# Moving the second expert batch's routing one round ahead, and reordering the joint between attention and cross-attention

**Profiler page.** One profiled execution on the slowest core, in us unless ns is written; L12 is line 12 of the kernel. 1 busy time (PEld: TensorE's weight loads), 2 busy tenths in 40 slices (PEclk: granted clock), 3 DMA queues, 4 the chain that ended last, 5 costly groups with the idle time before them and its releaser, 6 DMA issues. The chain is left out here.

```text
span 762.0 us, 14275 instructions
## 1 busy us (share of the span) xinstructions
PE 663.4 (87%) x5256; PEld 608.0 (80%) x5256; DVE 476.5 (63%) x1005; ACT 319.7 (42%) x704; POOL 232.0 (30%) x257
## 2 busy tenths in 40 slices
PE   5569798998989799998999989999888885988976
PEld 4447587777769799998999989999788875978876
DVE  3436375665725667786677767777778664555553
ACT  3215354545653344553454434544444334233240
POOL 8112333332541331312222121411424214232332
PEclk9759899999999999999999999999999997999998
DMA  7763556356200400000000000000000000000000
GB/s 242 208 186 112 165 159 193 99 181 165 70 4 1 138 1 1 16 15 0 0 0 18 10 0 0 0 0 0 1 1 1 1 1 1 29 1 29 9 18 29
DMA packets 25679, 40.11 MB, mean 53 GB/s; under 512 B 2336, under 2 KB 11424, under 8 KB 25632
## 3 DMA queue, kind: packets, MB, share of 16 engines
q1 hardware_dynamic: 25632, 39.49, 17.3%
HBM read 24.67 MB, written 14.68 MB: 52 GB/s over the span
## 5 line engine op out<-in xcount | busy, mean ns | idle before, releaser
L1904 PE MATMUL bank<-attn_hl,vg_hl 128*128 128x256 f32 x864 | 114.4, 294 | 13.9 <-POOL attn_hl L677 10.5
L1904 PEld LDWEIGHTS bank<-attn_hl,vg_hl 128*128 128x128 f32 x864 | 109.3, 201 | 15.1 <-POOL attn_hl L677 11.3
L1138 DVE TENSOR_REDUCE neg_max<-bank 128x2 f32<-128x512 f32 (+1 forms) x96 | 65.5, 691 | 79.5 <-PE bank L1623 52.1
L403 PE MATMUL bank<-slots_hl,whhT_hl 128*128 128x256 f32 x864 | 109.9, 284 | 0.0
L403 PEld LDWEIGHTS bank<-slots_hl,whhT_hl 128*128 128x128 f32 x864 | 104.5, 188 | 1.3 <-DVE vg_hl L1207 0.2
L760 ACT ACTIVATE pT<-bank 128x512 f32<-128x512 f32 x96 | 56.9, 597 | 61.7 <-PE bank L1636 46.2
L604 POOL TENSOR_SCALAR_AFFINE_SELECT pT<-pT 128x512 f32<-128x512 f32 x64 | 40.5, 636 | 116.1 <-ACT pT L760 116.1
L688 POOL TENSOR_TENSOR slots_hl<-slots,slots_hl 128x512 fp32r<-128x512 f32 x16 | 20.4, 1275 | 136.9 <-ACT slots_hl L724 136.9
L710 POOL TENSOR_TENSOR hid_hl<-hid,hid_hl 128x512 fp32r<-128x512 f32 x32 | 40.7, 1284 | 56.0 <-ACT hid_hl L724 56.0
L403 PE MATMUL bank<-x2T_hl,keys_hl 128*128 128x256 f32 x384 | 54.0, 298 | 0.0
L403 PEld LDWEIGHTS bank<-x2T_hl,keys_hl 128*128 128x128 f32 x384 | 51.1, 204 | 0.2
(11 more groups left out here) (187 smaller groups left out, 1353.5 us busy)
## 6 DMA issues: line engine op xcount, KB each, us to landing
q_rows<-q_hl SPq DMA_DIRECT2D x24, 256.0 KB
k_rows<-k_hl SPq DMA_DIRECT2D x24, 256.0 KB
q_op<-q_rows SPq DMA_DIRECT2D x32, 192.0 KB, 3.3
k_op<-k_rows SPq DMA_DIRECT2D x16, 384.0 KB, 5.1
xT_in<-in_xT_dram SPq DMA_DIRECT2D x4, 512.0 KB, 4.2
x_in<-in_x_dram SPq DMA_DIRECT2D x8, 256.0 KB, 6.6
c_in<-in_ctx_dram SPq DMA_DIRECT2D x8, 256.0 KB, 4.7
out_dram<-y_out SPq DMA_DIRECT2D x8, 256.0 KB, 2.1
```

The costliest lines, as they stand in the source:

```text
L403: mm = pe.matmul(dst, left(a), right(b), start=first and n == 0, stop=last and n == 2, skip_group_check=True)
L1138: dve.tensor_reduce(dst, src, AX.X, ALU.max, negate=True).then_inc(max_ok, 1)
L1904: mm = pe.matmul(halves(b)[:, m, :], vg_hl[:, j, v_part, 3 * t + r, q:q + P], attn_hl[:, j, at_part, t, :], start=n == 2 and a + m + t == ...
```

**Old kernel.**

| | before |
|---|---|
| median of the timed runs | 763.28 us |
| the profiled execution's own time | 763.76 us |
| its span | 762.0 us |
| PE busy | 663.4 us (87%) |
| DVE busy | 476.5 us (63%) |
| ACT busy | 319.7 us (42%) |
| POOL busy | 232.0 us (30%) |

**Task.**

```python
def reference(x, ctx, ...):
    x = layernorm(x + causal_attention(x, w_qkv, b_qkv, w_proj, b_proj))
    x = layernorm(x + cross(x, ctx, ...))
    return layernorm(x + experts(x, ...))

def cross(slots, P, ...):                 # per batch: slots (256, 256), P (256, 256)
    Pn = rmsnorm(P, input_norm_w)
    k, v = Pn @ Wk.T, Pn @ Wv.T
    for _ in range(3):
        q = rmsnorm(slots, slot_norm_w) @ Wq.T
        attn = softmax(q @ k.T * SCALE, axis=slots)      # over the slots
        attn = attn / (attn.sum(over context) + EPS)
        slots = gru_cell(attn @ v, slots, wih, whh, bih, bhh)
    return slots

def experts(x, expert_sel, keys, values, route_scale):
    p = sigmoid(x @ expert_sel.T)                        # (tokens, 16)
    index = top_k(p, 4); gate = p[index] / p[index].sum() * route_scale
    return sum_over_chosen(gate * (relu(x @ keys[e]) @ values[e]))
```

**Patch.** Three things are reordered; no arithmetic changes.

- Attention's tail: the scaling and softmax of the first cross unit (`scales`, `scale`, `soft`, `soft_sum`, `totals`, `weights`) come earlier, ahead of the last two context value groups of batch 1. The scale's broadcast goes to bank 2 instead of bank 1, and GpSimd takes the low part of the weights in the tail.
- Cross-attention: GpSimd takes the low part of the next pair's first weights before the two `rstd` of the pair's closing norms, instead of after them.
- Experts: `lT`, `route` and the exponential for the second batch are done at the end of the round before, `route` between the statistics and the normalization of the last output; `gT` stands early in the round. Round 0 has its own order: routing of its second batch after two gated groups, and the last pair's cross-attention norms spread later.

```diff
@@ -362,10 +362,10 @@
                       ("kT", 1): (0, vg_lo, due(6, -1, 9)), ("vg", 3): (1, cT_lo, due(2, -1, 4)),
-                      ("vg", 4): (0, kT_lo, due(2, -1, 4)), ("vg", 5): (1, vg_lo, due(6, -1, 10)),
+                      ("vg", 4): (1, vg_lo, due(6, -1, 10)), ("vg", 5): (0, kT_lo, due(2, -1, 4)),
                       ("ss", UNITS): (2, exp_ok, 3 * QUADS), ("sc", UNITS): (3, exp_ok, 3 * QUADS),
-                      ("ss", UNITS + 1): (2, ms_ok, due(UNITS, -1, UNITS + 1)),
-                      ("rb", UNITS): (1, vg_lo, due(6, -1, 12)), ("tt", UNITS): (2, ms_ok, due(UNITS, -1, UNITS + 2)),
+                      ("rb", UNITS): (2, ms_ok, due(UNITS, -1, UNITS + 1)),
+                      ("ss", UNITS + 1): (2, rb_ok, due(UNITS, -1, UNITS + 1)), ("tt", UNITS): (2, ms_ok, due(UNITS, -1, UNITS + 2)),
                       ("r", UNITS): (4, a_ok, 2 * B - 1), ("z", UNITS): (5, a_ok, 2 * B), ("hn", UNITS): (6, x1T_ok, B - 1)}
...
@@ -373,11 +373,11 @@
-        EXPERT_ORDER = [("gb", 0), ("gb", 1), ("lT", 1), ("h", 4), ("gb", 2), ("h", 5), ("gb", 3), ("h", 6), ("gT", 1), ("tT", 0),
-                        ("gb", 4), ("h", 7), ("gb", 5), ("lg", 0), ("gb", 6), ("gb", 7), ("tT", 1),
-                        ("half", 0), ("lT", 0), ("o", 0), ("lg", 1), ("half", 1), ("gT", 0), ("o", 1),
+        EXPERT_ORDER = [("gb", 0), ("gb", 1), ("gT", 1), ("h", 4), ("gb", 2), ("h", 5), ("gb", 3), ("h", 6),
+                        ("gb", 4), ("h", 7), ("tT", 0), ("gb", 5), ("gb", 6), ("gb", 7), ("lg", 0), ("tT", 1),
+                        ("half", 0), ("lT", 0), ("o", 0), ("lg", 1), ("half", 1), ("gT", 0), ("o", 1), ("lT", 1),
                         ("h", 0), ("h", 1), ("h", 2), ("h", 3)]
-        AHEAD = (("tT", 0), ("tT", 1), ("lg", 0), ("lT", 0), ("lg", 1), ("gT", 0), ("h", 0), ("h", 1), ("h", 2), ("h", 3))
+        AHEAD = (("tT", 0), ("tT", 1), ("lg", 0), ("lT", 0), ("lg", 1), ("gT", 0), ("lT", 1), ("h", 0), ("h", 1), ("h", 2), ("h", 3))
...
@@ -623,6 +623,12 @@
+            def attn_lo(i, u):
+                j = u % 2
+                pool.wait_ge(at_hi, due(UNITS, i, u + 1))
+                pool.tensor_tensor(attn_hl[:, j, LO, :, :], attn[:, j, :, :],
+                                   f32(attn_hl[:, j, HI, :, :]), ALU.subtract).then_inc(at_lo, 1)
             def first_context(quad):
...
@@ -630,10 +636,12 @@
                     next_slots_lo(-1, 1)
-                elif quad == QUADS + 2:
+                elif quad == QUADS + 1:
                     slot_norm(-1, UNITS)
...
                     slot_norm(-1, UNITS + 1)
+                elif quad == QUADS + 7:
+                    attn_lo(-1, UNITS)
...
@@ -671,15 +679,11 @@
             def cross(i, last=False):
-                def attn_lo(u):
-                    j = u % 2
-                    pool.wait_ge(at_hi, due(UNITS, i, u + 1))
-                    pool.tensor_tensor(attn_hl[:, j, LO, :, :], attn[:, j, :, :],
-                                                    f32(attn_hl[:, j, HI, :, :]), ALU.subtract).then_inc(at_lo, 1)
                 for u in range(UNITS):
...
                         slot_norm(i, u + 1)
-                    attn_lo(u)
+                    if u > 0:
+                        attn_lo(i, u)
                     if u == 4 and not last:
...
@@ -697,6 +701,7 @@
                     slot_norm(i, UNITS + 1)
+                    attn_lo(i, UNITS)
                     rstd(i, var2, rstd2, std2, 1, 0)
...
@@ -709,8 +714,8 @@
                                            f32(hid_hl[:, j, HI, 2 * g:2 * g + 2, :]), ALU.subtract).then_inc(h_lo, 1)
-                        if first and n < 2:
-                            rstd(PAIRS - 1, var2, rstd2, std2, n + 1, n)
+                        if first and n in (3, 4):
+                            rstd(PAIRS - 1, var2, rstd2, std2, n - 2, n - 3)
                 for j in range(2):
...
@@ -820,9 +825,9 @@
-            def scale(i, u):
+            def scale(i, u, b=1):
                 act.wait_ge(rb_mm, due(UNITS, i, u + 1))
-                copy(rs_bc[:, u % 2, :], bank[1][:, 0:T]).then_inc(rb_ok, 1)
+                copy(rs_bc[:, u % 2, :], bank[b][:, 0:T]).then_inc(rb_ok, 1)
...
@@ -864,12 +869,13 @@
                     context_values_hi(-1, 1, 0, True)
+                    scale(-1, UNITS, 2)
                 elif quad == QUADS + 3:
+                    soft(-1, UNITS)
+                elif quad == QUADS + 4:
                     context_values_hi(-1, 1, 1, True)
+                elif quad == QUADS + 5:
                     context_values_hi(-1, 1, 2, True)
-                elif quad == QUADS + 4:
-                    scale(-1, UNITS)
-                    soft(-1, UNITS)
                 elif quad == QUADS + 7:
...
@@ -1016,9 +1022,12 @@
             cross(PAIRS - 1, last=True)
-            def text(i, j):
-                act.wait_ge(x2_ok, due(2, PAIRS - 1, 2))
+            def text(i, j, first=False):
+                if first:
+                    act.wait_ge(uT_mm, due(2, PAIRS - 1, 2))
+                else:
+                    act.wait_ge(x2_ok, due(2, PAIRS - 1, 2))
                 act.wait_ge(tT_mm, due(2, i, j + 1, back=1))
...
@@ -1045,29 +1054,33 @@
-            def experts(i, last):
+            def experts(i, last, first=False):
                 def hidden_hi(n):
...
                 hidden_hi(0)
-                exp_logits(i, 1, 1)
+                if first:
+                    exp_logits(0, 1, 1)
+                else:
+                    gates_hi(i, 1, 1)
                 hidden_hi(1)
...
                 if not last:
-                    text(i + 1, 0)
+                    text(i + 1, 0, first)
                 hidden_hi(2)
...
                 if not last:
-                    text(i + 1, 1)
+                    text(i + 1, 1, first)
                 hidden_hi(3)
                 relu(i, 6)
-                gates_hi(i, 1, 1)
+                if first:
+                    gates_hi(0, 1, 1)
+                hidden_hi(4)
+                relu(i, 7)
                 if not last:
                     expert_text_hi(i + 1, 0, 0)
-                hidden_hi(4)
-                relu(i, 7)
                 hidden_hi(5)
...
@@ -1075,6 +1088,7 @@
                     gates_hi(i + 1, 0, 0)
+                    exp_logits(i + 1, 1, 1)
                     for n in range(4):
...
@@ -1082,7 +1096,8 @@
             gates_hi(0, 0, FIRST_TEXT[0])
-            with act.Fori(0, PAIRS - 1) as i:
+            experts(0, False, True)
+            with act.Fori(1, PAIRS - 1) as i:
                 experts(i, False)
...
@@ -1275,17 +1290,16 @@
                     keep_scale(-1)
+                    soft(-1, UNITS)
                 elif quad == QUADS + 3:
-                    context_values_lo(-1, 1, 1, True)
-                    context_values_lo(-1, 1, 2, True)
                     mean_square(-1, UNITS + 1, 2)
                 elif quad == QUADS + 4:
-                    soft(-1, UNITS)
+                    soft_sum(-1, UNITS)
+                    context_values_lo(-1, 1, 1, True)
                 elif quad == QUADS + 5:
-                    soft_sum(-1, UNITS)
-                elif quad == QUADS + 7:
                     totals(-1, UNITS)
                     weights(-1, UNITS)
+                    context_values_lo(-1, 1, 2, True)
...
@@ -1537,31 +1551,33 @@
             def experts(i, last, first=False):
-                links[0] = EXPERT_LINKS_BEFORE
+                links[0] = EXPERT_LINKS_BEFORE * (1 if first else 2)
...
                 gated(0)
+                if not first:
+                    gates_lo(i, 1, 1)
                 gated(1)
+                if first:
+                    route(0, 0, 1)
                 gated(2)
-                if first:
-                    last_norm(0)
-                route(i, i, 1)
                 gated(3)
                 if first:
+                    gates_lo(0, 1, 1)
+                    last_norm(0)
+                gated(4)
+                if first:
                     last_norm(1)
-                gates_lo(i, 1, 1)
+                gated(5)
                 if not last:
                     expert_text_lo(i + 1, 0, 0)
-                for n in range(4, 6):
-                    gated(n)
-                if not last:
-                    logits(i + 1, 0, 0)
                 gated(6)
...
                 if not last:
+                    logits(i + 1, 0, 0)
                     expert_text_lo(i + 1, 1, 1)
...
@@ -1573,9 +1589,11 @@
                     dve.wait_ge(stored[j], due(1, i, 1, back=1, step=16))
-                    layer_norm(i, expert_chain, EXPERT_LINKS, lambda t: u3[:, t, :], stats3, mv3, std3, var3, rstd3, j + 1,
-                               lambda t: y_out[:, j, t, :], y_ok)
-                assert last or links[0] == EXPERT_LINKS_BEFORE + EXPERT_LINKS
+                    moments(i, expert_chain, EXPERT_LINKS, lambda t: u3[:, t, :], stats3, mv3, std3, var3)
+                    if j and not last:
```

(18 more changed lines are left out.)

**Outcome.** Change in run time: -2.7%.

The changed kernel took 742.7 us (median of 4 runs, 739.7 to 745.8), beside 764.05 us (median of 4 runs, 760.7 to 765.9) for the kernel before. The ratio is 0.9727, with a 95% interval of 0.9690 to 0.9764: 21.35 us faster, between 18.0 and 23.7 us by the interval (764.05 times 1 minus its ends). The two profiled executions took 763.76 and 744.92 us, with spans of 762.0 and 743.2 us, so the traces explain 18.8 us.

The account below looks back on a forecast made before the run. TensorE was taken to set the pace, with short waits for VectorE and GpSimd. Gains of 4.5 + 5 + 15.5 = 25 us at best, put at 21 us likeliest, gave 742 us, range 734 to 752.

Parts of the forecast that it names:

- That TensorE sets the pace, with short waits for chains on VectorE and GpSimd: Where the change acts: TensorE bounds, idling briefly for VectorE and GpSimd; slower matmuls after each idle stretch add about a microsecond or more.
- Rounds 1 to 3 of the experts: Experts: 3.6 us of waits and 1 us of slower matmuls vanish, up to 1 us returns; 3.5 us a round, 10.5 in all.
- Round 0 of the experts: Experts' first round: keeps its routing and norms, in an order that lets groups flow; about 5 us gained.
- Attention's end: Attention's tail: with softmax ahead of the value groups, first inputs start once the next scores are out; 4 to 5 us.
- The joints of pairs: Cross-attention between pairs: the 3.44 us GpSimd wait goes, a new wait precedes the sums; 1.7 us each, 5 over three.
- The sum: Whole kernel: 4.5 + 5 + 15.5 = 25 us at best, likeliest gain 21 us.
- a general allowance for VectorE: At the joints: VectorE's fuller fixed order takes some gain back, lowering 25 us at best to 21 us likeliest.
- The slower side: Experts: routing at a round's end delays gated groups, 4 us a round beyond savings, about 768 us; chance of slower 0.03.

**Why the prediction was right as a whole, and where it missed.**

**The main cause.** The kernel got 21.35 us faster (764.05 to 742.7). More than half of it is the routing of the experts' second batch, moved out of the middle of the round: rounds 1 to 3 are 11.6 us shorter together by the trace, and the experts' part alone made the kernel 12.4 us faster (764.16 to 751.75). Most of the rest is softmax ahead of the last value groups at attention's end, with GpSimd's low part in time: 5.7 us by the trace, 6.9 us when made alone. The two runs with one part each add up to 19.3 us. The order of the experts was changed in several places at once and always together, so that it is the routing's place rests on the waits that went with it.

**That TensorE sets the pace, with short waits for chains on VectorE and GpSimd: right.** In rounds 1 to 3 of the experts its waits fell from 11.3 to 4.1 us, and each round got shorter. A timeline of PE in round 1 before and after shows it:

```profile
669.90 0.38 PE L1877 MATMUL bank<-ident,gate 128*16 128x128 f32 x2 [1.93 <-DVE gate L1436]
...
672.34 0.60 PE L1997 MATMUL bank<-gateT_hl,spread 128*128 128x256 f32 x2 [1.62 <-DVE gateT_hl L1093]
...
672.74 2.77 PE L403 MATMUL bank<-x2T_hl,keys_hl 128*128 128x256 f32 x12
```

```profile
654.90 0.64 PE L2020 MATMUL bank<-gateT_hl,spread 128*128 128x256 f32 x4
655.37 0.38 PE L1895 MATMUL bank<-ident,gate 128*16 128x128 f32 x2
655.51 1.68 PE L403 MATMUL bank<-x2T_hl,keys_hl 128*128 128x256 f32 x12
```

Before, TensorE stopped for the gates and again for their spread, and the next 12 key products took 2.77 us instead of 1.6 to 1.7. After (the second fence), the gates are ready when it asks, and the granted clock of the round is 1.00 (30.52 us) where it was 0.95 (33.84 us).

**Rounds 1 to 3 of the experts, forecast 10.5 us: right in size, 11.6 measured, with the cost in another place.** Waits of 3.6 us and slow matmuls of 1 us a round were to go, and up to 1 us was to come back at the next round's first gates. That cost was not there: routing ends on VectorE at 653.95 us and the first gated group starts at 655.41, right behind the first gate products, so it costs nothing there. What is left is 4.1 us of small waits in three rounds, the longest 0.62 us, for gated groups, relu and x2T. Nor was the gain even: 3.3 and 3.2 us in rounds 1 and 2, 5.1 in round 3, where TensorE was idle 3.3 us less and busy 1.8 us less, at a granted clock of 0.94 instead of 0.88.

**Round 0 of the experts, forecast 5 us: wrong, 0.1 measured.** The forecast said that round 0 keeps its routing and norms in an order that lets groups flow, and gave 5 us for it; it did not work out when, in that order, the engines would be ready. VectorE still does one routing and two norms there. Three waits went (for the gates 3.98 us, for x2f 4.15, for the gates' transposed part 2.17), and others came, timeline of PE in round 0 of the changed kernel:

```profile
623.98 0.76 PE L2020 MATMUL bank<-gateT_hl,spread 128*128 128x256 f32 x2 [3.61 <-DVE gateT_hl L1108]
...
632.09 0.80 PE L2020 MATMUL bank<-gateT_hl,spread 128*128 128x256 f32 x2 [3.79 <-DVE hid L1559]
...
634.72 4.36 PE L403 MATMUL bank<-values_hl,hid_hl 128*128 128x256 f32 x24
```

The first wait is for the gates' low part. Routing itself was early, and TensorE turned the gates at 619.99 us, but ScalarE wrote their high part only at 623.03, behind other work in its fixed order, and VectorE takes the low part behind that:

```profile
619.99 0.38 PE L1895 MATMUL bank<-ident,gate 128*16 128x128 f32 x2 [0.42 <-DVE gate L1450]
...
623.03 0.36 ACT L729 ACTIVATE gateT_hl<-bank 16x256 fp32r<-16x256 f32 x1
```

The second is for a gated group that stands behind the second norm. In the whole round TensorE's waits fell only from 11.6 to 9.1 us, and its busy time grew from 31.0 to 33.4 us. The value products behind them take 4.36 us, where later ones take 3.09: the stretch from 634.72 to 640.0 has a granted clock of 0.73. From gates to value products the round got 1.8 us shorter (22.84 to 21.07), and 1.7 us went back behind them, in slower matmuls and the next batch's turned logits (18.49 to 20.18).

**Attention's end, forecast 4 to 5 us: 5.7 measured, with one condition more than it named.** With softmax ahead of the value groups the first inputs were to start as soon as the next scores are out, and they do: 13.42 us after the tail's start instead of 19.13. But they need GpSimd's low part as well, of which the forecast said nothing here. With that part alone put back behind GpSimd's constants, TensorE waited 4.49 us for it, the second unit's input products started 32.72 us after the tail's start (27.06 in the changed kernel, 32.89 before), and the kernel took 745.6 us. So by the trace nearly the whole gain hangs on GpSimd's place too.

**The joints of pairs, forecast 1.7 us each and 5 in all: wrong, 0.45, 0.32 and 0.32 us at the three joints and 0.6 in all of cross-attention.** Its first half was right: the wait of 3.44 us for GpSimd goes, and since VectorE begins the next softmax only behind two norms, a wait before the sums comes instead (2.99 us); the sums start 2.1 us earlier, counted from the output transposes (12.16 to 10.10 us). What failed is the step from there to the gain: it booked the sums' earlier start in full and put nothing for slow matmuls behind the new wait, though it had said itself that matmuls after an idle stretch are slower. They moved along: the 28 input products went from 5.08 us to full speed, and the 36 state products from 4.59 to 6.13 us, which eats 1.5 of the 2.1 us. With only the joints undone the kernel took 743.2 us against 742.7, a difference within the scatter, and its joints took 17.83 to 17.92 us instead of 17.6. With the two norms of each joint left out it took 730.0 us, wait and slow products were gone, and a joint was 4.8 us shorter: the norms in VectorE's order ahead of the softmax are the limit there.

**The sum.** The terms were 4.5 + 5 + 15.5 = 25 us, cut to 21 by a general allowance for VectorE. Measured by the traces they are 5.7 + 0.6 + 11.6 = 17.9 us, and the timed runs gave 21.35 us with 18.0 as the interval's end. That the total came out near the forecast is in good part luck: two missed terms, some 9 us too large, were covered by that allowance, which was not worked out from any row, by small excesses in the two other terms and by a timed gain above the traces'.

**The slower side** was that routing at a round's end would delay the gated groups by 4 us a round. It did not: in the changed kernel TensorE has 48 key products (6.0 us) to do meanwhile, and routing takes 3.0 us on VectorE (650.92 to 653.95).

**What to carry to other kernels.**

Before a vanished wait is booked as gain, ask what the engines behind it still have to do in that stretch: where the work left the stretch (rounds 1 to 3) most of the wait came off (11.3 to 4.1 us), where it was only reordered (round 0, the joints) most of it came back under another name. Price slow matmuls with the wait that causes them: removing a wait and getting another of nearly the same length behind it saves little of either. And compare stage by stage at rows that both traces have; an untouched stage can vary by more than a small part of the change is worth (here by 5 us).

**What the runs showed of the hardware.**

**The clock behind a wait.** At the first joint before the change PE waits 3.44 us and the granted clock of the next 4.92 us is 0.65, between the two levels of 1.2 and 2.4 GHz; at the same joint with the same code in the kernel with the experts' part alone, the wait is 3.45 us and the clock stays at 1.00:

```profile
350.40:355.32 4.92, 4.92 (x29) 4.92 (x30) 3.49 (x9) 2.72 (x8) 0.00 (x0) 0.65 0.00 0
```

```profile
348.73:352.03 3.30, 3.30 (x28) 3.30 (x29) 2.96 (x8) 1.82 (x6) 0.00 (x0) 1.00 0.00 0
```

These are rows of busy time by stretch: bounds, length, then busy time and count of PE, weight loads, VectorE, ScalarE and GpSimd, granted clock and DMA. The same 28 products took 5.08 us in one and 3.46 in the other. In the four kernels with the old joints (the one before, each of the experts' part and attention's end alone, and the changed one with its joints undone), eleven of the twelve waits (3.44 to 3.46 us) were followed by slow input products, 1.5 to 2.8 us more than 3.46; the slowest in the kernel with the experts' part alone:

```profile
440.17 6.14 PE L1917 MATMUL bank<-attn_hl,vg_hl 128*128 128x256 f32 x28 [3.44 <-POOL attn_hl L677]
```

The six joints with the new wait, 2.99 to 3.01 us, in the changed kernel and in the one with GpSimd's low part of pair 0 late, were all followed by slow matmuls (6.1 us for the 36 state products instead of 4.6). So a wait of this length mostly, but not always, costs 1.5 us or more on top. The Trainium skill, page "TensorE: Matmul & The Clock Gate", section "Part 1: The HAM clock gate", says that the array has only these two rates and that the number of slow matmuls at a kernel's start differs between runs of one kernel. The traces agree, and show the like behind a wait in mid-kernel.

**VectorE held by GpSimd.** The first instruction of routing, one small addition on `prb`, has a usual length of 0.18 us. In the middle of rounds 1 to 3 before the change it took 1.18, 1.18 and 1.10 us, while GpSimd took its low parts:

```profile
664.17 2.55 POOL L710 TENSOR_TENSOR hid_hl<-hid,hid_hl 128x512 fp32r<-128x512 f32 x2 [4.74 <-ACT hid_hl L724]
...
665.58 1.18 DVE L1409 TENSOR_SCALAR prb<-prb 128x32 f32<-128x32 f32 x1
```

It ends at 666.76 us and GpSimd's second part at 666.72. At the round's end, where GpSimd is idle, it took 0.18 us (its longest in the changed kernel, 1.29 us, is the one that stayed in the middle of round 0). Moving routing thus also took about 1 us off its chain in each of these rounds. That GpSimd holds the addition up is read from the two ends; no run changes GpSimd's place alone. The Trainium skill, page "SBUF — State Buffer", section "SBUF: two separate sides", says that VectorE, in some of its instructions, and GpSimd share a pair of ports as an exclusive lock for the length of an instruction; the trace agrees, with ends 0.04 us apart.
